# Operand constants by ScalarE, keys stored per batch, and the last norm in two steps of two tiles

**Trace summary.** One profiled execution on the slowest core, in us unless ns is written; L12 is line 12 of the kernel. 1 busy time (PEld: TensorE's weight loads), 2 busy tenths in 40 slices (PEclk: granted clock), 3 DMA queues, 4 the chain that ended last, 5 costly groups with the idle time before them and its releaser, 6 DMA issues.

```text
span 377.8 us, 7018 instructions
## 1 busy us (share of the span) xinstructions
PE 335.4 (89%) x2130; PEld 271.8 (72%) x2130; DVE 271.2 (72%) x1068; ACT 248.8 (66%) x484; POOL 101.2 (27%) x110
## 2 busy tenths in 40 slices
PE   1547989999999998999999999999999989969990
...
DVE  3966756438587745978878999529787475799985
ACT  1340776875768697887886676753876758466771
POOL 2999214213022010022224531101200101453411
PEclk9855899999999999999999999999999999999996
...
GB/s 122 84 72 161 133 92 189 148 0 3 82 61 21 82 57 85 115 51 103 25 3 3 0 69 3 0 2 0 3 63 66 76 57 1 3 0 2 2 0 56
DMA packets 30011, 19.77 MB, mean 52 GB/s; under 512 B 14371, under 2 KB 25463, under 8 KB 29719
## 3 DMA queue, kind: packets, MB, share of 16 engines
...
q10 hardware_dynamic: 1135, 0.45, 0.4%
...
## 4 chain that ended last, share of the span: by engine, by line
PE 71%; DVE 10%; ACT 5%; issue 5%; POOL 4%; DMA 2%; SPq 1%; POOLq 0%; ACTq 0%; DVEq 0%
PE ps L1411 12%; PE ps L1229 8%; PE ps L1438 6%; PE ps L1362 6%; PE ps L1361 6%; PE ps L1233 5%; PE ps L1235 5%; PE ps L1234 5%; PE ps L1374 4%; PE ps L1372 4%; PE ps L1340 4%; PE ps L1393 2%; DVE neg_max L1119 2%; POOL k_low L680 1%; DVE hbn L1170 1%
## 5 line engine op out<-in xcount | busy, mean ns | idle before, releaser
L1411 PEld LDWEIGHTS ps<-dn,hid_T 128*128 128x128 f32 x512 | 59.7, 192 | 1.3 <-DVE x L1137 0.3
L1411 PE MATMUL ps<-dn,hid_T 128*128 128x128 f32 x512 | 60.5, 275 | 0.0
L1119 DVE TENSOR_REDUCE neg_max<-ps 128x4 f32<-128x308 f32 x128 | 51.8, 468 | 9.5 <-PE ps L1340 9.2
L855 ACT ACTIVATE hid_T<-ps 128x512 f32<-128x512 f32 x64 | 36.4, 596 | 29.2 <-PE ps L1411 18.9
L711 POOL TENSOR_TENSOR rstd<-var_e,neg_half 128x4 f32<-128x4 f32 x16 | 16.2, 1013 | 140.8 <-DVE var_e L1069 140.8
L832 ACT ACTIVATE prob<-ps 128x512 f32<-128x512 f32 x80 | 43.0, 602 | 4.7 <-PE ps L1362 2.4
L1161 DVE SCALAR_TENSOR_TENSOR x<-ps,comb,x 128x128 f32<-128x128 f32 x128 | 36.0, 343 | 12.5 <-PE ps L1411 11.6
L1361 PE MATMUL ps<-m_top,k_top 109*128 109x512 f32 x96 | 40.3, 420 | 0.0
L1340 PE MATMUL ps<-k_top,m_top 109*128 109x308 f32 x128 | 30.6, 355 | 9.8 <-DMA k_low<-k_dram 6.2
L1362 PE MATMUL ps<-m_low,k_low 80*128 80x512 f32 x96 | 38.0, 396 | 0.0
L1340 PEld LDWEIGHTS ps<-k_top,m_top 109*128 109x128 f32 x128 | 22.5, 206 | 16.3 <-issue 11.1
...
## 6 DMA issues: line engine op xcount, KB each, us to landing
...
```

The lines of the kernel that those rows point to most:

```text
L855: s.activation(hid_T[:, hid_at.slot((u, e)), half], ps[:, bank_of(kind, u, arg), :], ACT.Silu).then_inc(sems["silu_done"], 1)
L1119: v.tensor_reduce(neg_max[:, max_at.slot(u), t, quad * QH:(quad + 1) * QH] .rearrange("p (c h) -> p c h", h=2), ps[:, bank_of(kind, u, arg ...
L1411: ins = m(ps[:, to, t * P:(t + 1) * P], hid_T[:, h, half, t * P:(t + 1) * P], dn0[:, arg, half], start=(half == 0), stop=(half == 1))
```

**Starting point.**

- time, median of 3: 381.78 us (381.46 to 387.19)
- profiled execution: 379.87 us, its span 377.8 us
- TensorE matmul (PE): 335.4 us busy, 89%
- VectorE (DVE): 271.2 us, 72%
- ScalarE (ACT): 248.8 us, 66%
- GpSimd (POOL): 101.2 us, 27%

**Computes.**

```python
def _layernorm(x): return (x - mean(x)) / sqrt(var(x) + eps)

x = x + attn0(_layernorm(x), ctx, ctx, mask0, ...)   # 16 heads of 8, 77 keys from ctx
x = x + moe0(_layernorm(x), ...)                     # 8 experts, 128 -> 256 -> 128, silu, top 2
x = x + attn1(_layernorm(x), ctx, ctx, mask1, ...)   # 16 heads of 8, two joined projections
h = _layernorm(x)
x = x + moe1(h):                                     # 4 experts, norm of the hidden, relu, top 2
        out = sum_of_top2(expert_out * weight)
        return layer_norm(out, on_g, on_b)           # the "last norm"
```

**Change tried.** The constants of the key operands are copied by ScalarE out of the identity matrix, where GpSimd cleared both operands and wrote them by selects; GpSimd now only clears their gaps. The first four weights are waited for in two pairs (a new setup part W0_V), and the order of ScalarE's first loads changes. k_dram has a row that repeats the first keys, so that a unit's keys come in six transfers and not nine, and the store of a layer's keys is six transfers, two of them for batch 0, with semaphores of their own. The last norm's statistics, shift, scaling and store are steps of two token tiles each, with two slots. ORDER is new.

```diff
-W0_T, CTX_T, K0, V0, COLS, W1_T, ROWS, JOINED, JOINED_BIAS, K1, V1 = range(1, 12)
+W0_T, CTX_T, K0, W0_V, V0, COLS, W1_T, ROWS, JOINED, JOINED_BIAS, K1, V1 = range(1, 13)
 ORDER = steps_of("""
-load.a0.0 ln.a0.0 load.a0.1 setup.a0.W0_T setup.a0.CTX_T ln_hat.a0.0 mask.a0.0 setup.a0.K0 load.a0.2 setup.a0.V0
-mask_T.a0.0 setup.a0.CASTS setup.a0.COLS xhat_T.a0.0 setup.a0.W1_T setup.a0.ROWS setup.a0.JOINED keys.a0.0
-load.a0.3 query.a0.0 peak.a0.0 peak.a0.1 peak.a0.2 peak.a0.3 peak.a0.4 peak.a0.5 peak.a0.6 peak.a0.7 peak.a0.8
+load.a0.0 load.a0.1 setup.a0.W0_T mask.a0.0 ln.a0.0 mask_T.a0.0 load.a0.2 load.a0.3 const.a0.0 const.a0.1
+setup.a0.CTX_T setup.a0.K0 setup.a0.W0_V setup.a0.V0 ln_hat.a0.0 setup.a0.CASTS setup.a0.COLS setup.a0.W1_T
+ln.a1.0 attn_bias.a1.0 mask.a1.0 setup.a0.ROWS xhat_T.a0.0 ln_hat.a1.0 keys.a0.0 mask_T.a1.0 values.a1.0
+values.a0.0 query.a0.0 setup.a0.JOINED xhat_T.a1.0 peak.a0.0 peak.a0.1 peak.a0.2 peak.a0.3 peak.a0.4 peak.a0.5
...
-route.f3.0 out_stats.f2.0 turn1.f3.3 turn1.f3.4 turn1.f3.5 turn1.f3.6 turn1.f3.7 down1.f3.0 out_shift.f2.0
-down1.f3.1 down1.f3.2 down1.f3.3 out_stats.f3.0 out_shift.f3.0 out_hat.f2.0 out_hat.f3.0
+turn1.f3.2 turn1.f3.3 route.f3.0 down1.f3.0 turn1.f3.4 turn1.f3.5 turn1.f3.6 turn1.f3.7 out_stats.f2.0
+down1.f3.1 out_shift.f2.0 down1.f3.2 out_stats.f2.1 down1.f3.3 out_shift.f2.1 out_stats.f3.0 out_stats.f3.1
+out_shift.f3.0 out_hat.f2.0 out_shift.f3.1 out_hat.f2.1 out_hat.f3.0 out_hat.f3.1
 """)
+STORES = (2, 4)
-MOVES = {"keys_moved": ("keys", 3 * 3), ...
+MOVES = {"keys_moved": ("keys", 3 * 2), ...
-        k_dram = nc.dram_tensor("k_dram", (2, P, 2, B, PW), F32, kind="Internal").ap()
+        k_dram = nc.dram_tensor("k_dram", (2, P, 2, B, PW + MAIN), F32, kind="Internal").ap()
-        out_at = Ring(1, unit_of("out_stats"))
+        out_at = Ring(2, unit_of("out_stats"))
         # SyncE, setup K0 and K1
-                    sp.dma_start(k_dram[layer].rearrange("p t b k -> p t (b k)"), k_nat[:])\
-                      .then_inc(k_stored[layer], 16)
+                    own = k_nat[:].rearrange("p t (b k) -> p t b k", b=B)
+                    for at, n in ((0, PW), (PW, MAIN)):
+                        sp.dma_start(k_dram[layer, :, :, 0, at:at + n], own[:, :, 0, 0:n]).then_inc(k_stored[layer][0], 16)
+                    for part in range(2):
+                        for at, n in ((0, PW), (PW, MAIN)):
+                            sp.dma_start(k_dram[layer, :, part, 1:B, at:at + n], own[:, part, 1:B, 0:n])\
+                              .then_inc(k_stored[layer][1], 16)
         # SyncE, keys
-                        for c, at, keys in ((0, 0, slice(0, PW)), (1, PB, slice(MAIN, PW)), (1, MAIN + 64, slice(0, MAIN))):
-                            sp.dma_start(to[row + c * n:row + (c + 1) * n, i, :, at:at + keys.stop - keys.start]
-                                         .bitcast(F32), from_k[c, :, :, keys]).then_inc(moved["keys_moved"][i], 16)
+                        for c in range(2):
+                            sp.dma_start(to[row + c * n:row + (c + 1) * n, i, :, c * PB:c * PB + PW].bitcast(F32),
+                                         from_k[c, :, :, c * MAIN:c * MAIN + PW]).then_inc(moved["keys_moved"][i], 16)
         # GpSimd
+            for operand in (k_top, k_low):
+                g.memset(operand[:].rearrange("p i q x -> p (i q) x")[:, :, PW:PB].bitcast(F32), 0.0)\
+                 .then_inc(ident_made, 1)
-            def operand_constants(i):
-                g.memset(k_top[:, i].bitcast(F32), 0.0).then_inc(operand_zero, 1)
-                g.memset(k_low[:, i].bitcast(F32), 0.0).then_inc(operand_zero, 1)
-                pool.wait_ge(operand_zero, 2 * i + 2)
-                for at, first, n in ((0, 0, KEYS), (PB, KA, KB), (MAIN + 64, 0, KA)):
-                    own = k_top[:, i, :, at:at + 2 * n].rearrange("p q (k h) -> p q k h", h=2)
-                    g.affine_select(out=own, in_=own.bitcast(F32), compare_op=ALU.not_equal, fill=1.0,
-                                    base=-QD - first, pattern=[[0, QUADS], [-1, n], [0, 2]], channel_multiplier=1)
...
         # ScalarE
+                elif kind == "const":
+                    for at, first, n in ((0, 0, KEYS), (PB, KA, KB), (MAIN + 64, 0, KA)):
+                        s.activation(k_top[:, arg, :, at:at + 2 * n].rearrange("p q (k h) -> p q k h", h=2),
+                                     ident[:, QD + first:QD + first + n].unsqueeze(1).unsqueeze(3)
+                                     .broadcast_to([P, QUADS, n, 2]), ACT.Copy)
+                    for c in range(2):
+                        ins = s.activation(k_low[:, arg, :, c * PB:c * PB + PW].rearrange("p q (k h) -> p q k h", h=2),
+                                           ident[:, LOW:LOWX].rearrange("p (q c h) -> p q c h", q=QUADS, c=2)[:, :, c]
+                                           .unsqueeze(2).broadcast_to([P, QUADS, KEYS, 2]), ACT.Copy)
+                    ins.then_inc(sems["operand_made"], 1)
                 elif kind == "out_shift":
-                    wait(act, "out_mshift", u, 0)
-                    for t in range(NT):
+                    wait(act, "out_mshift", u, arg)
+                    for t in range(2 * arg, 2 * arg + 2):
         # VectorE, W0_T: wv and wo now in a part W0_V of their own
-                    split_qk(0, bank)
-                    v.tensor_copy(wv[:, 0], ps[:, bank, 2 * P:3 * P])
-                    freed(v.tensor_copy(wo[:, 0], ps[:, bank, 3 * P:4 * P]))
+                    freed(split_qk(0, bank))
         # VectorE, out_stats; out_shift and out_hat in the same way
-                    for t in range(NT):
-                        ins = v.bn_stats(out_bn[:, t], x[:, u.b, t])
+                    for t in some:
+                        ins = v.bn_stats(out_bn[:, slot, t], x[:, u.b, t])
```

More of the change, by code:

```diff
@@ L122 @@
[L122 to L166, removed]
@@ L172 @@
[L172 to L176, removed]
@@ L177 @@
-mask_T.b3.0 ln_hat.b3.0 sums.b2.0 weigh.b2.0 xhat_T.b3.0 scores.b2.5 scores.b2.6 sums_T.b2.0 query.b3.0
-q_top.b3.0 q_top.b3.1 q_top.b3.2 scores.b2.7 scores.b2.8 peak.b3.0 peak.b3.1 peak.b3.2 peak.b3.3 scores.b2.9
-q_copy.b3.0 peak.b3.4 peak.b3.5 peak.b3.6 peak.b3.7 peak.b3.8 peak.b3.9 peak.b3.10 weigh.b2.1 q_top.b3.3
-sums.b2.1 peak.b3.11 peak.b3.12 peak.b3.13 sums_T.b2.1 peak.b3.14 peak.b3.15 heads_T.b2.0 values.b3.0 q_max.b3.0
-q_max.b3.1 peak_T.b3.0 q_max.b3.2 q_max.b3.3 attn_out.b2.0 scores.b3.0 scores.b3.1 scores.b3.2 scores.b3.3
@@ new lines @@
+setup.a0.CTX_T setup.a0.K0 setup.a0.W0_V setup.a0.V0 ln_hat.a0.0 setup.a0.CASTS setup.a0.COLS setup.a0.W1_T
+ln.a1.0 attn_bias.a1.0 mask.a1.0 setup.a0.ROWS xhat_T.a0.0 ln_hat.a1.0 keys.a0.0 mask_T.a1.0 values.a1.0
+values.a0.0 query.a0.0 setup.a0.JOINED xhat_T.a1.0 peak.a0.0 peak.a0.1 peak.a0.2 peak.a0.3 peak.a0.4 peak.a0.5
+keys.a1.0 peak.a0.6 peak.a0.7 peak.a0.8 peak.a0.9 peak.a0.10 peak.a0.11 attn_bias.a0.0 q_top.a0.0 q_top.a0.1
+q_top.a0.2 q_top.a0.3 q_copy.a0.0 peak.a0.12 peak.a0.13 peak.a0.14 peak.a0.15 load.a0.4 query.a1.0
@@ new lines @@
+setup.a0.JOINED_BIAS q_top.a1.0 q_top.a1.1 q_top.a1.2 peak.a1.0 q_max.a0.0 q_max.a0.1 q_max.a0.2 q_max.a0.3
+q_top.a1.3 peak.a1.1 peak_T.a0.0 peak.a1.2 peak.a1.3 peak.a1.4 peak.a1.5 scores.a0.0 scores.a0.1 scores.a0.2
+peak.a1.6 scores.a0.3 scores.a0.4 peak.a1.7 peak.a1.8 setup.a0.UPS peak.a1.9 peak.a1.10 scores.a0.5 q_copy.a1.0
+scores.a0.6 peak.a1.11 peak.a1.12 peak.a1.13 peak.a1.14 peak.a1.15 weigh.a0.0 scores.a0.7 scores.a0.8
+scores.a0.9 peak_T.a1.0 load.a0.5 load.a0.6 load.a0.7 setup.a0.K1 weigh.a0.1 q_max.a1.0 q_max.a1.1 q_max.a1.2
@@ new lines @@
+sums.a0.0 sums.a0.1 scores.a1.0 load.a0.8 q_max.a1.3 sums_T.a0.0 sums_T.a0.1 scores.a1.1 scores.a1.2 scores.a1.3
+heads_T.a0.0 cast0.m0.0 keys.b0.0 scores.a1.4 scores.a1.5 attn_out.a0.0 scores.a1.6 weigh.a1.0 ln.m0.0 sums.a1.0
+load.a0.9 scores.a1.7 scores.a1.8 ln_hat.m0.0 scores.a1.9 setup.a0.V1 xhat_T.m0.0 sums_T.a1.0 cast0.m0.1
+cast0.m0.2 cast0.m0.3 sums.a1.1 weigh.a1.1 up0.m0.0 up0.m0.1 up0.m0.2 sums_T.a1.1 mask.b0.0 gate.m0.0 up0.m0.3
+route.m0.0 heads_T.a1.0 cast0.m0.4 cast0.m0.5 down0.m0.0 mask.b1.0 cast0.m0.6 up0.m0.4 up0.m0.5 cast0.m0.7
@@ new lines @@
+mask_T.b0.0 attn_out.a1.0 keys.b1.0 ln.m1.0 up0.m0.6 up0.m0.7 up0.m0.8 down0.m0.1 down0.m0.2 ln_hat.m1.0
+up0.m0.9 up0.m0.10 up0.m0.11 cast1.f0.0 cast1.f0.1 up0.m0.12 down0.m0.3 xhat_T.m1.0 down0.m0.4 down0.m0.5
+up0.m0.13 up0.m0.14 up0.m0.15 gate.m1.0 route.m1.0 down0.m0.6 down0.m0.7 up0.m1.0 up0.m1.1 up0.m1.2 up0.m1.3
+ln.b0.0 ln_hat.b0.0 down0.m1.0 down0.m1.1 up0.m1.4 up0.m1.5 up0.m1.6 cast1.f0.2 cast1.f0.3 xhat_T.b0.0 ln.a2.0
+down0.m1.2 up0.m1.7 up0.m1.8 query.b0.0 down0.m1.3 mask.a2.0 q_top.b0.0 q_top.b0.1 q_top.b0.2 peak.b0.0
@@ new lines @@
+peak.b0.1 peak.b0.2 mask_T.b1.0 up0.m1.9 up0.m1.10 up0.m1.11 peak.b0.3 peak.b0.4 peak.b0.5 peak.b0.6 peak.b0.7
+peak.b0.8 down0.m1.4 peak.b0.9 peak.b0.10 q_top.b0.3 up0.m1.12 up0.m1.13 ln_hat.a2.0 peak.b0.11 peak.b0.12
```

(78 more changed lines are left out.)

97 lines of the change are left out of this document (45 added, 52 removed).

**Estimate beforehand.** TensorE was taken to bound the kernel over most of its span (89% busy), but not at the start and in the tail. 381.8 less 6.5 (start), 1 (second batch's preparation) and 1.3 (tail) gave 373.0 us, range 368.0 to 378.5.

**Effect.** Run time went down by 4.1%.

The changed kernel takes 367.66 us, median of 4 runs (366.45 to 369.27). Its ratio to the kernel before is 0.9594, 95% interval 0.9488 to 0.9699: faster by some 4%. Executions of the kernel before fall into a fast state (23 of 48 taken later, 378.5 to 382.2 us, median 380.7) and a slow one (25, 385.9 to 388.0 us), ratios go by the fast ones, and against that median the changed kernel stands at 0.966. The profiled spans are 377.8 us before and 364.7 after, 13.1 us less, which is 0.965.

The account below looks back on a forecast made before the run.

Parts of the forecast that it names:

- GpSimd's selects hold the start: Start: selects for the key operand's constants end at 25.47 us, delaying key transfers and VectorE; first peak matmul at 31.05.
- ScalarE makes a set in about 3 us and both by 16 us: Start: ScalarE writes one key operand's constants in five copies, about 3 us; both operands' are done at about 16 us.
- The first peak at 24 or 25 us, 6 to 7 us earlier, and 1 us more for the second batch: Start: first peak matmul 6 to 7 us earlier; second batch's preparation, done in the gap, gives about 1 us more.
- TensorE carries the gain to the end: After the start: TensorE, busy from there on, carries nearly all of the 6 to 7 us to the end.
- The tail gives 1.3 us: Behind the last matmul: two steps of two tiles take parts of the last norm off the path, about 1.3 us.
- The rest of the order is worth nothing, or costs: Middle: no gain counted for the new order; late evictions and late keys there could eat the start's gain, 384 us.
- the way to 384 us: Middle, the opposing case: TensorE meets late evictions and late keys, losing the start's gain and some more, 384 us.

**Why the prediction was right in direction and short in size.**

The measured cause, first. The changed kernel took 367.66 us where 373.0 had been forecast, just below the lower end of the range. TensorE is busy for 335.4 us before and after and waits 13.1 us less. 8.9 us of that are in the first 60 us. 7.5 of them are idle time ahead of the first peak (20.0 to 12.5 us), and GpSimd's selects alone hold them: with only the constants moved to ScalarE, TensorE's idle time ahead of the first peak was 12.5 us too. The new order of the start adds little to that: between the first peak and 60 us TensorE idled 0.15 us with it and 1.9 without (constants alone), and with the selects put back into the changed kernel it makes the start worse, 24.3 us idle in the first 60 against 21.5 before. The other 4.2 us are the new order of the work behind 60 us: the four kernels that kept the old order behind the first unit's last peak idled 20.7 to 21.4 us there, the three with the new one 16.7 to 16.9.

The spans of the single changes look less orderly, because TensorE's clock comes in. With the constants alone the span fell by 4.2 us and not by 7, as 25.5 us of busy time ran at half clock against 19.4 before; half of the difference, 3.0, is the rise in busy time. Putting the selects back into the changed kernel costs 10.6 us of span: 11.7 more idle time in the start, 0.2 behind it, 1.2 less busy time. Putting the old order back costs 11.8: 6.0 idle in the start, of which most is the place of one group of loads behind six stores (moving them ahead brought the first peak 3.9 us forward), 4.0 behind it, and 1.8 of busy time. In the changed kernel itself the clock nearly cancels, 20.1 us at half clock against 19.4. That is luck: nothing in the forecast or in the change aimed at it.

- *GpSimd's selects hold the start.* Right. The forecast had two routes, keys held until 25.47 us and VectorE stalled; with the constants alone on ScalarE the first peak moved from 31.05 to 24.34 and VectorE's 128x4 operation fell from 2.40 to 0.16 us. The stall is the stronger route in the new order: with the selects put back, VectorE reached the second mask so late that TensorE waited 5.72 us. By the Trainium skill, "SBUF — State Buffer", section "Who interferes with whom", a VectorE instruction with two SBUF inputs contends with a GpSimd instruction that reads SBUF, not with one that only writes it, and the loser waits for the whole instruction. The traces agree: the 128x4 operation, whose two inputs are in SBUF, took 2.40 us beside a select, which reads, and two products with two SBUF inputs took 1.51 us both beside GpSimd's clears, which only write, and with GpSimd idle. That rule does not cover all of the stall: a cast and a scalar operation of 128x4 with one input took 2.24 and 2.59 us beside the selects and 0.17 and 0.23 without them.
- *ScalarE makes a set in about 3 us and both by 16 us.* Somewhat long: 2.7 us a set (1.40 for three copies, 1.31 for two), both done at 13.05.
- *The first peak at 24 or 25 us, 6 to 7 us earlier, and 1 us more for the second batch.* The sum of 7.5 us is close to the measured 8.9, but it is made up otherwise. The first peak came at 26.89, 4.2 us earlier. ScalarE reached the query only behind the second batch's norm (four scalings, 1.65 us from 22.68), and SyncE issued the last key transfer at 23.4 to 23.8 us, behind six stores of 0.6 us each and not 0.45, where the forecast had the keys landed at 23. But the work that stands ahead of the peak is work done: 3.3 us of idle time went with it, and 1.4 more between 40 and 60 us.
- *TensorE carries the gain to the end.* Right for idle time, and the sum had no term for the clock. With the constants alone, 7.0 us less idle time gave 4.2 us less span. In the changed kernel the missing term did no harm, by luck as said.
- *The tail gives 1.3 us.* Wrong: 0.0. From the last matmul's end to the span's end it was 9.87 us before and 9.92 after. The steps of two tiles did shorten the way from VectorE's last addition to the end, from 377.80 - 369.08 = 8.7 us to 364.70 - 356.90 = 7.8, but the statistics of the second half of unit f2, the one before the last, now stand between the last experts' additions on VectorE (354.90 to 355.86 in the timeline), and the last addition ends 2.1 us behind the last matmul instead of 1.2.
- *The rest of the order is worth nothing, or costs.* This is the step that failed and the main reason why the forecast was short: the sum had no term for the new order of the middle, and named it only as the way to 384 us. It gave 4.2 us, 2.7 of them between 60 and 280 us (219.09 against 216.36 us busy) and 1.5 before the last matmul. Against that stand 1.3 us forecast for the tail and not found. That a reordering could cost was borne out, but not by late evictions and keys: the changed kernel with the new order up to the first unit's last peak and the old one from there took 383.23 us, 1.006 of before, with 6.1 us less idle time in all and 9.2 us more busy time, from the clock.

What stays open is why the clock rises when it does. With that same kernel, new start and old rest, it rose for good at 50.7 us, in the changed kernel at 38.3, though both starts are alike but for the order of two values steps and a first peak 1.1 us later. It is priced (a microsecond of busy time at half clock costs half a microsecond) and not explained. Which of the many steps moved in the middle gave the 4.2 us was not taken apart either.
